# Warm-up matmuls that wait for loads, bands issued on two queues, and one image sum moved to VectorE

## What was changed

Two of the four transfers of the first bands (partitions 56 to 111) are issued by ScalarE, ahead of image 0's sum, the other two by SyncE with a semaphore of their own. Three warm-up matmuls are added when pair 1 has landed, two more when SyncE's half of the bands has; the one between the convolutions of pairs 0 and 1 goes. The sum of image 9 is moved from ScalarE to VectorE, between layer 1's signs and adds of pair 1. The comparison of a pair's odd image on ScalarE comes one image sum earlier from pair 2 on. The means of pair 0 are brought ahead of the last part of pair 1's convolution.

```diff
-WARM_UP = (28, 3, 1)
+WARM_UP = (28, 3, 0)
+WAITS_WARM_UP = (3, 2)
-DVE_SUMMED = (1, 3, 5)
+DVE_SUMMED = (1, 3, 5, 9)
...
             sp.wait_ge(*rows_stored_up_to(0))
-            load_bands(sp, 0, 0, FIRST_BANDS, bands_loaded[0])
+            load_bands(sp, 0, 0, FIRST_BANDS, upper_bands_loaded, range(0, H // 2, COPIES))
             load(2)
...
             load_first_sums(act, 0, FIRST_BANDS, bands_loaded[0])
+            act.wait_ge(constants_set, GAPS)
+            act.wait_ge(*rows_stored_up_to(0))
+            load_bands(act, 0, 0, FIRST_BANDS, bands_loaded[0], range(H // 2, H, COPIES))
             for i in range(SLOTS * PAIR):
...
-                sum_images(summed, summed + PAIR)
-                summed += PAIR
+                needed = PAIR if p < SLOTS else PAIR - 1
+                sum_images(summed, summed + needed)
                 if p + SLOTS < PAIRS:
                     compare((p + SLOTS) * PAIR + 1)
+                sum_images(summed + needed, summed + PAIR)
+                summed += PAIR
...
                     bit1(p, half)
+                if p == 1:
+                    sum_image(9)
                 for part in vector_parts(p):
...
-                    if p == 0:
-                        pe.wait_ge(dve_sum_ready, len(DVE_SUMMED))
+                    if (p + SLOTS) * PAIR + 1 in DVE_SUMMED:
+                        pe.wait_ge(dve_sum_ready, DVE_SUMMED.index((p + SLOTS) * PAIR + 1) + 1)
...
-                    pe.wait_ge(bands_loaded[g], (H // COPIES + (LAYERS if g else 1)) * DMA)
+                    pe.wait_ge(bands_loaded[g], (H // COPIES + LAYERS if g else H // COPIES // HALVES + 1) * DMA)
...
             warm_up(WARM_UP[1])
+            pe.wait_ge(loaded[1], DMA)
+            warm_up(WAITS_WARM_UP[0])
+            pe.wait_ge(upper_bands_loaded, H // COPIES // HALVES * DMA)
+            warm_up(WAITS_WARM_UP[1])
             for part in range(len(PARTS)):
                 conv(0, 0, part)
...
             for part in range(len(PARTS)):
+                if part == len(PARTS) - 1:
+                    bring_means(0)
                 conv(0, 1, part)
-            bring_means(0)
```

More of the change, by code:

```diff
@@ L142, in sign_conv_kernel @@
         layer1_loaded = sem("layer1_loaded")
+        upper_bands_loaded = sem("upper_bands_loaded")
         bands_loaded = [sem(f"bands_loaded{g}") for g in range(GROUPS)]
```

## The computation

```python
def _gn(v, G=32, eps=1e-5):
    g = v.reshape(B_, H_, W_, G, C_ // G)
    m = jnp.mean(g, axis=(1, 2, 4), keepdims=True)
    s = jnp.var(g, axis=(1, 2, 4), keepdims=True)
    return ((g - m) / jnp.sqrt(s + eps)).reshape(v.shape)
# _L0_conv_ref, _L1_conv_ref: ste_sign(x) is +1 where x >= 0, else -1
xq, kq = ste_sign(x), ste_sign(kernel)          # 3x3, 'SAME', one filter per channel
x = x + _L0_conv_ref(_gn(x), L0_conv_kernel)    # x: (16, 112, 112, 256) float32
x = x + _L1_conv_ref(_gn(x), L1_conv_kernel)
```

## Where the time went without the edit

| what | before |
|---|---|
| median of the timed runs | 189.31 us (189.16 to 191.77) |
| the profiled execution's own time | 186.91 us |
| its span, slowest core (core 1) | 185.0 us (cores: 182.0 to 185.0) |
| PE, VectorE, ScalarE, GpSimd busy | 92%, 89%, 82%, 59% |
| chain that ended last | PE 80%, DMA 5%, issue 3%, ScalarE 3%, VectorE 3% |
| moved by DMA | 54.85 MB, mean 296 GB/s; SyncE's queue busy 94.6% |
| granted TensorE clock, core 1, 13.5 to 17.1 us | 0.53 (1.00 from 1.6 to 12.7 us) |
| DMA share, core 1, 165 to 170, 170 to 175, 175 to 180, 180 to 185 us | 0.89, 0.75, 0.83, 0.15 |

### One profiled run, no edit

How to read it: one execution, slowest core, us unless ns; L and a number is a source line. 1 busy time by engine, 2 the same in 40 slices (tenths; PEclk the granted TensorE clock), 3 DMA queues, 4 the chain that set the end, 5 groups by cost and what they waited for, 6 DMA issues and landing times.

```text
span 185.0 us, 5413 instructions; the slowest of 8 cores (182.0 to 185.0 us)
## 1 busy us (share of the span) xinstructions
PE 169.3 (92%) x1643; PEld 153.8 (83%) x1643; DVE 164.6 (89%) x306; ACT 151.8 (82%) x293; POOL 108.3 (59%) x160
## 2 busy tenths in 40 slices
PE   6969697999999999999999999999999999999900
PEld 2348587999999999999999999999999999999700
DVE  6975687999999999999999999999999999999920
ACT  3725789999999999999999999999999999956200
POOL 3795743686666666666566666666666666661400
PEclk9996999999999999999999999999999999999995
DMA  5999999999999999999999999999999999998681
GB/s 137 241 252 253 253 282 253 282 254 243 329 323 288 359 333 278 356 317 251 357 347 329 336 322 301 290 306 360 340 340 312 344 397 363 355 334 304 226 268 47
DMA packets 9740, 54.85 MB, mean 296 GB/s; under 512 B 1619, under 2 KB 1622, under 8 KB 9714
## 3 DMA queue, kind: packets, MB, share of 16 engines
q1 hardware_dynamic: 9472, 54.13, 94.6%
q10 hardware_dynamic: 242, 0.41, 0.6%
HBM read 28.19 MB, written 26.31 MB: 295 GB/s over the span
## 4 chain that ended last, share of the span: by engine, by line
PE 80%; DMA 5%; issue 3%; ACT 3%; DVE 3%; SPq 1%; ACTq 0%; POOL 0%; DVEq 0%; POOLq 0%
PE slots L681 77%; PE slots L655 3%; DMA bands<-band_rows 2%; DMA band_rows<-rows 2%; ACT unread L455 1%; ACT unread L465 1%; DVE pairs L612 1%; DMA row_taps<-k 1%; DVE signs L605 1%; SPq L281 1%; DVE rows L266 0%; PE slots L641 0%; ACT compared L492 0%; DVE means L597 0%; DVE row_taps L545 0%
## 5 line engine op out<-in xcount | busy, mean ns | idle before, releaser
L681 PE MATMUL slots<-signs,bands 113*128 113x224 bf16 x1536 | 157.4, 260 | 3.7 <-DVE signs L605 2.3
L681 PEld LDWEIGHTS slots<-signs,bands 113*128 113x128 fp8e4 x1536 | 144.9, 99 | 12.0 <-issue 4.7
L605 DVE SCALAR_TENSOR_TENSOR signs<-slots,pairs 112x448 bf16<-112x448 f32 x128 | 79.3, 683 | 0.5 <-PE slots L655 0.4
L612 DVE TENSOR_TENSOR pairs<-pairs,slots 112x448 f32<-112x448 f32 x126 | 71.9, 616 | 0.0
L455 ACT ACTIVATE unread<-pairs 112x896 bf16<-112x896 f32 x61 | 57.3, 947 | 2.9 <-DMA pairs<-x 1.5
L465 ACT ACTIVATE unread<-slots 112x896 bf16<-112x896 f32 x60 | 54.4, 912 | 5.3 <-PE slots L681 4.7
L429 POOL TENSOR_SCALAR steep<-pairs,means 112x896 bf16<-112x896 f32 x30 | 30.3, 1011 | 33.4 <-DVE means L597 33.4
L492 ACT ACTIVATE compared<-pairs,means 112x896 bf16<-112x896 f32 x30 | 31.0, 1035 | 3.2 <-DVE means L597 3.2
L369 POOL TENSOR_SCALAR signs<-steep 112x896 bf16<-112x896 bf16 x30 | 28.4, 948 | 4.6 <-POOL steep L429 4.6
L369 POOL TENSOR_SCALAR signs<-compared 112x896 bf16<-112x896 bf16 x30 | 28.6, 952 | 0.0
L386 POOL TENSOR_TENSOR pair_sums<-pair_sums,conv_sums 112x2 f32<-112x2 f32 x30 | 5.8, 195 | 16.8 <-ACT unread L465 16.8
(11 more groups left out here) (41 smaller groups left out, 30.2 us busy)
## 6 DMA issues: line engine op xcount, KB each, us to landing
pairs<-x SPq DMA_DIRECT2D x32, 784.0 KB, 26.8
out<-pairs SPq DMA_DIRECT2D x30, 784.0 KB, 27.1
bands<-band_rows SPq DMA_DIRECT2D x12, 148.7 KB
out<-pairs SPq DMA_DIRECT2D x3, 392.0 KB, 5.2
band_rows<-rows SPq DMA_DIRECT2D x4, 152.2 KB
out<-pairs ACTq DMA_DIRECT2D x1, 392.0 KB, 7.5
bands<-band_rows SPq DMA_DIRECT2D x4, 74.6 KB
bands<-band_rows SPq DMA_DIRECT2D x4, 74.2 KB
```

What stands on the lines that cost most here:

```text
L605: nc.vector.scalar_tensor_tensor(sign_of(1, i, channels), slot_of(i)[:, channels, :], minus_mean1(i), item(i)[:, channels, :], ALU.subtrac ...
L612: nc.vector.tensor_tensor(where, where, taken, ALU.subtract).then_inc(added, 1)
L681: last = nc.tensor.matmul(slots[:, p % SLOTS, c, 0:PAIR * W], bands[:, g % BAND_RING, at:at + M], signs[layer][:, p % RING, c, :, dx:dx + ...
```

## Forecast, written ahead of the run

The prediction took the draining of transfers to bound the slowest cores. It counted 0.6 of the 1.5 us shift as reaching the end: 189.3 - 0.6 = 188.7 us, between 187.3 and 190.0.

## Timing with the edit

The kernel now needs 3.3% more time.

| what | before | after |
|---|---|---|
| median of the timed runs | 189.24 us | 195.08 us (194.53 to 195.49) |
| ratio to before | 1 | 1.0326, interval 1.0274 to 1.0378 |
| span of the profiled execution, slowest core | 185.0 us (core 1) | 192.9 us (core 2) |
| the profiled execution's own time | 186.91 us | 194.53 us |
| PE, VectorE, ScalarE, GpSimd busy | 92%, 89%, 82%, 59% | 92%, 86%, 78%, 56% |

The kernel became 3.3% slower. Measured once more beside another run of the kernel before, it took 195.14 us against 190.30, ratio 1.0195, interval 1.0126 to 1.0265; the experiments stand beside kernels before of 189.78 us (the first four) and 190.30 us (the last two). The ratios and their intervals leave disturbed runs out and are not the quotients of these medians (195.14 over 190.30 would be 1.0254).

The account below looks back on a forecast made before the run.

Parts of the forecast that it names:

- TensorE and VectorE "should stand about 1.5 us earlier in the steady part": Steady part: the start's gains together move both engines about 1.5 us earlier, of which 0.6 us reaches the end.
- Warm-ups that keep the clock, 1.5 us back: Core 1's start: warm-up matmuls filling TensorE's idle stretch keep the full clock and give back about 1.5 us.
- The split of the bands "gains little": At the start: ScalarE issues its two band transfers no sooner than SyncE did, so little is gained.
- the 0.9 us by which image 0's sum starts later: ScalarE's start: image 0's sum starts some 0.9 us later, nearly hidden by 28 warm-ups ahead of its mean.
- Image 9's sum on VectorE, 0.2 us net: Ahead of pair 2's means: shortens TensorE's 1.00 us wait, costs VectorE a reduction of about 1.07 us; 0.2 net.
- "The slowest cores end with the draining of their transfers": At the end: transfers, not arithmetic, end the slowest cores, 8.2 us after the last adds on core 1.
- The way to the other side that was named, 190.4 us: Warm-ups wait for half the bands, the clock falls later, VectorE's extra sum delays the steady part 1.07 us: about 190.4 us.

Follow-up runs that it names:

- the first four: Changed kernel, order undone: 189.03 us; also all band transfers on SyncE: 189.58; kernel before, comparison ahead of one image sum: 194.01; ahead of both: 219.06.
- the last two: Changed kernel, order kept, all four band transfers issued by SyncE: 192.46 us; changed kernel unchanged, measured again: 195.14 us.

## Looking back

### Why the prediction was wrong

The main cause of the measured loss (195.08 us for 189.24) is the order of three instructions on ScalarE, which the change turned around in nearly every pair from the third on: the comparison of the odd image now stands ahead of the second image sum. The comparison waits for means that come 1.4 us after the convolution sums; two image sums of 0.93 us used to fill that time, one does not. ScalarE stands still for 0.47 us a pair, the period of the steady part grows from 4.86 to 5.17 us, and over 27 pairs that is 8 us. With that order alone put into the kernel before, the kernel took 194.01 us (ratio 1.0212); with that order alone taken out of the changed kernel, 189.03 us (1.0025); with the comparison ahead of both sums in the kernel before, 219.06 us at 6.10 us a pair (one run).

Point by point:

- **TensorE and VectorE "should stand about 1.5 us earlier in the steady part": the step that failed.** The forecast took the steady part as unchanged and only shifted. It had no term for the reordered comparison, though the change puts it ahead of an image sum in 27 of 32 pairs. What the runs showed in its place is 0.3 us more in each of these pairs, some 8 us in all. The profile before had what was needed. ScalarE's period was nearly full (waits of 0.16 us a pair), and the time from the end of the second convolution sum to the end of VectorE's copy of the means was 1.25 us (103.79 to 105.04 in the period of core 1 from 100 us on), covered by two image sums of 0.93 us each and not by one.
- **Warm-ups that keep the clock, 1.5 us back: did not come on most cores.** On core 0 of the changed kernel the warm-ups ran, TensorE then stood idle for another 2.32 us, the granted clock from 16 to 22 us was 0.54, and the next 36 matmuls took 6.22 us. On core 4, where the bands had come by the time the warm-ups ended, the clock stayed at 1.00 and the same 36 took 3.64 us. They took 3.64 us on core 7 too and 5.29 to 6.38 us on the other six. With all four transfers back on SyncE's queue and the rest of the change kept, they took 3.64 to 3.75 us on all eight cores. So the warm-ups did their work where they reached up to the first real matmul, and the transfers decided that. An idle stretch did not always cost the clock: in the repeat of the changed kernel core 6 idled 2.93 us and the 36 still took 3.64 us. The 1.5 us were also sized on one core: in the kernel before, the 18 matmuls that took 3.36 us on core 1 took 1.90 us on cores 0, 4, 5 and 6, which had nothing to win there. The Trainium skill's page "TensorE: Matmul & The Clock Gate" (section "What's actually happening") gives the array the two rates 1.2 and 2.4 GHz; the trace agrees: on core 2 of the changed kernel the granted clock is 0.50 from 16 to 20 us and 1.00 from 40 to 160.
- **The split of the bands "gains little": it cost.** The first convolution of the median core went from 13.1 to 15.5 us, and with all four transfers back on SyncE's queue it was 13.5 us with the order on ScalarE undone too and 13.4 with it kept. The Trainium skill's page "DMA: Bandwidth & Descriptors" (section "Issuing engines are not separate DMA queues") says that issuing on several engines saves only issue time, as all run on the same DMA engines. The trace agrees that no transfer time was won, and here landing came later: on core 0 the two halves were issued 0.5 us apart (7.98 and 8.48 us), and the matmuls that wait for them began 2.9 us apart (13.37 and 16.28). On core 1 issue time was not saved either, since ScalarE issued its two transfers at 8.33 us, behind another transfer's issue, where SyncE had issued them at 7.73. Why ScalarE's share lands that late was not tried; SyncE issues pair 2's load right beside it, which is an argument and no proof. The 28 warm-ups were to hide nearly all of the 0.9 us by which image 0's sum starts later. It started 0.8 to 1.9 us later, and TensorE waited for it by 0.48 to 1.08 us on seven of the eight cores.
- **Image 9's sum on VectorE, 0.2 us net: right in sign, too small.** TensorE's wait of 1.00 us ahead of pair 2's means is gone. On core 0 the copies of the means of pairs 1 and 2 are 5.58 us apart, where they were 6.03; that is 0.45 us. VectorE's extra reduction did not take it back: with the order taken out of the changed kernel, the next copy comes 4.80 us later, where it came 4.84 before the change.
- **"The slowest cores end with the draining of their transfers": right for the kernel before.** On core 1, 8.2 us lay between the last adds and the end before, and 4.25 after; so of 9.0 us that the arithmetic lost there, the core lost 5.1. It is also the likely reason why the late start alone cost nothing that could be measured (189.03 us without the reordering, 189.58 with the transfers put back too), while with the reordering putting the transfers back gave 192.46 us against 195.14. The intervals of these last two overlap (ratios 1.0098 to 1.0185 and 1.0126 to 1.0265), so that the one loss uncovers the other is likely and not shown.

The way to the other side that was named, 190.4 us, had two parts. The first, that the warm-ups wait for one half of the bands and the clock falls all the same, came true on six of eight cores. The second, VectorE's extra sum, had the price. That sum is taken once, not in every pair, and with it and the late start kept the kernel was at 189.03 us.

### What to carry to other kernels

When an instruction moves within an engine's order inside a loop, price it first and by the loop: find what it waits for, the round trip to that from the last instruction which feeds it, and the work that stands between. If the work left is shorter than the round trip, the difference is paid in every iteration, whatever the change wins once at the start. And look at which of arithmetic or transfers ends last on the slowest cores: a loss in the one can stay hidden behind the other: of 9.0 us that the arithmetic of one core lost here, the core lost 5.1.

### What was not expected of the hardware

In the changed kernel ScalarE issued two transfers of 74.6 KB each at 8.3 to 8.5 us (on seven of the eight cores), and TensorE waited for a band transfer ahead of its first convolution on six cores; the median core began it at 15.5 us, and with all four issued by SyncE at 13.4 to 13.5. On core 0 the halves can be told apart: the warm-ups that wait for SyncE's half began at 13.37 us, and the convolution that waits for ScalarE's at 16.28.

```profile
13.37 0.59 PE L635 MATMUL slots<-idle 112*128 112x512 bf16 x2 [0.21 <-DMA bands<-band_rows]
16.28 1.17 PE L690 MATMUL slots<-signs,bands 113*128 113x224 bf16 x6 [2.32 <-DMA bands<-band_rows]
17.25 0.77 PE L650 MATMUL slots<-pair_sums,minus_averager 112*112 112x1 f32 x4
17.88 6.22 PE L690 MATMUL slots<-signs,bands 113*128 113x224 bf16 x36
```
